# Attention scores in four 64x64 corners of TensorE, keys placed in head slots by strided DMAs

## The edit

The weight columns of queries and keys are reordered once at the start, so that partition 64u + 8d + s of a projection holds channel d of head slot s in half u of the heads, and both sequences of a tile lie side by side in the columns. Projections become one matmul of 128 columns of weights and 256 moving columns for each of plain and half-swapped weights. A score tile becomes four matmuls, each of 64 partitions of queries (one sequence, one half of the heads) into 64 output partitions. `q_bd` gives way to `q_rot`, written by one addition. The eight masked copies on ScalarE give way to eight DMAs per pair of tiles on the sync queue, each from the 16 partitions of one head slot in `k_rot` to the same partitions in `k_bd`; `k_rot` becomes a ring of two. The mask constants go; the rotary tables come in by sixteen small DMAs on ScalarE's queue.

```diff
-        wk = by_row[:, 0:2 * D].rearrange("p (w e) -> p w e", w=2)
-        wq = by_row[:, 2 * D:4 * D].rearrange("p (w e) -> p w e", w=2)
+        kq_cols = by_row[:, 0:4 * D].rearrange("p (c s d) -> p c d s", s=8, d=HD)
+        kq_by_dim = sb("kq_by_dim", [P, 4, D])
+        wk = kq_by_dim[:, 0:2]
+        wq = kq_by_dim[:, 2:4]
         wv = by_row[:, 4 * D:5 * D]
         wo = by_row[:, 5 * D:6 * D]
-        turn_tab = by_row[:, 6 * D:7 * D].rearrange("p (w s) -> p w s", w=2)
+        by_dim = sb("by_dim", [P, D + E + 8])
+        turn_tab = by_dim[:, 0:D].rearrange("p (w s) -> p w s", w=2)
         gate_w = by_row[:, 7 * D:7 * D + E]
...
-        rope_mul = sb("rope_mul", [P, 2, 2, 2, S])
-        rope_sum = sb("rope_sum", [P, 2, 2, S])
-        q_part = sb("q_part", [P, 2, 2, S])
-        k_rot = sb("k_rot", [P, 2, 2, S])[:]
-        k_bd = sb("k_bd", [P, 2, 2, 2, 8, S])
-        q_bd = sb("q_bd", [P, 2, 2, 2, 2, S])
+        rope_mul = sb("rope_mul", [P, 2, 4, S])
+        rope_sum = sb("rope_sum", [P, 4, S])
+        q_part = sb("q_part", [P, 4, S])
+        k_rot = sb("k_rot", [P, 2, 4, S])
+        k_bd = sb("k_bd", [P, 2, 8, 2 * P])
+        q_rot = sb("q_rot", [P, 2, 4, S])
...
+            def place_keys(ii, k):
+
+                if k % 2 == 0 and runs(ii, k, 6):
+                    n = LAP // 2 * ii + (k - 6) // 2
+                    r = (k - 6) // 2 % 2
+                    sp.wait_ge(k_rot_ready, n + 1)
+                    if runs(ii, k, 10):
+                        sp.wait_ge(score_done, 2 * n - 2)
+                    for h in range(8):
+                        sp.dma_start(k_bd[h:P:8, r, h, :],
+                                     k_rot[h:P:8, r].rearrange("p c s -> p (c s)")).then_inc(keys_in[r], 16)
+
...
-                    unit = LAP // 2 * ii + (k - SCORE) // 2
-                    pe.wait_ge(q_bd_ready, 2 * unit + 2)
-                    pe.wait_ge(k_bd_ready, 2 * unit + 2)
+                    pair = LAP // 2 * ii + (k - SCORE) // 2
+                    queries, keys, free = all_counted(pe, pair + 1, 128 * (LAP // 4 * ii + (k - SCORE) // 4 + 1), t)
+                    pe.wait_ge(q_rot_ready, queries)
+                    pe.wait_ge(keys_in[n], keys)
                     if runs(ii, k, SCORE + 1):
-                        pe.wait_ge(shifted, t)
-                    for u in range(2):
-                        nc.tensor.matmul(score_ps[:, u, :],
-                                         q_bd[:, n, h, u].rearrange("p b q -> p (b q)"),
-                                         k_bd[:, n, h, u].rearrange("p h k -> p (h k)"),
-                                         start=True, stop=True).then_inc(score_done, 1)
+                        pe.wait_ge(shifted, free)
+                    for b in range(2):
+                        for u in range(2):
+                            rows_u = slice(64 * u, 64 * u + 64)
+                            last = nc.tensor.matmul(score_ps[64 * b:64 * b + 64, u, :],
+                                                    q_rot[rows_u, n, 2 * h + b, :],
+                                                    k_bd[rows_u, n, :, P * h + 64 * b:P * h + 64 * b + 64],
+                                                    start=True, stop=True)
+                    last.then_inc(score_done, 1)
...
-                        for u in range(2):
-                            for b in range(2):
-                                last = nc.tensor.matmul(
-                                    proj_ps[64 * b:64 * b + 64, 256 * turn + 128 * u:256 * turn + 128 * u + 128],
-                                    w[:, turn, 64 * u:64 * u + 64],
-                                    turned[:, r:r + 2, src, 64 * b:64 * b + 64],
-                                    start=True, stop=True)
+                        last = nc.tensor.matmul(proj_ps[:, 256 * turn:256 * turn + 256], w[:, turn, :],
+                                                turned[:, r:r + 2, src, :], start=True, stop=True)
                     last.then_inc(proj_done, 1)
...
         @program.scalar
         def _(act):
+            for u in range(2):
+                for d in range(HD):
+                    nc.scalar.dma_start(by_dim[64 * u + 8 * d:64 * u + 8 * d + 8, :],
+                                        a["by_row"][d:64:HD, 6 * D:7 * D + E + 8]).then_inc(tab_in, 16)
             act.wait_ge(w_in, 16 * W_LOADS)
...
-            def spread_keys(ii, k, lag, heads):
-
-                n = LAP // 2 * ii + (k - lag) // 2
-                act.wait_ge(k_rot_ready, n + 1)
-                if runs(ii, k, lag + 4):
-                    act.wait_ge(score_done, 4 * n - 4)
-                for h in heads:
-                    last = nc.scalar.activation(k_bd[:, (k - lag) // 2 % 2, :, :, h, :],
-                                                k_rot.rearrange("p u t k -> p t u k"), ACT.Copy,
-                                                scale=head_mask[:, h:h + 1])
-                last.then_inc(k_bd_ready, 1)
...
                     pool.wait_ge(rope_added, n + 1)
-                    if runs(ii, k, 5):
-                        pool.wait_ge(k_bd_ready, 2 * n)
-                    nc.gpsimd.tensor_tensor(k_rot, rope_sum[:], kb_tab[:], ALU.add).then_inc(k_rot_ready, 1)
+                    if runs(ii, k, 7):
+                        pool.wait_ge(keys_in[r], 128 * (LAP // 4 * ii + (k - 3) // 4))
+                    nc.gpsimd.tensor_tensor(k_rot[:, r], rope_sum[:], kb_tab[:], ALU.add).then_inc(k_rot_ready, 1)
...
+            nc.vector.tensor_copy(kq_by_dim[:].rearrange("p w (u d s) -> p (w u) d s", u=2, d=HD), kq_cols).then_inc(d_set, 1)
...
+            dve.wait_ge(tab_in, 16 * 2 * HD)
...
-                        dve.wait_ge(score_done, 4 * n - 4)
-                    for b in range(2):
-                        rows_b = slice(64 * b, 64 * b + 64)
-                        nc.vector.tensor_tensor(
-                            q_bd[rows_b, (k - lag) // 2 % 2, :, :, b, :],
-                            q_part[rows_b].rearrange("p u t k -> p t u k"),
-                            rope_mul[rows_b, 1].rearrange("p u t k -> p t u k"), ALU.add).then_inc(q_bd_ready, 1)
+                        dve.wait_ge(score_done, 2 * n - 2)
+                    nc.vector.tensor_tensor(q_rot[:, (k - lag) // 2 % 2], q_part[:], rope_mul[:, 1],
+                                            ALU.add).then_inc(q_rot_ready, 1)
```

More of the change, by code:

```diff
@@ L126, in flamingo_block @@
         alike = sb("alike", [P, D + E + 2])
-        wk = by_row[:, 0:2 * D].rearrange("p (w e) -> p w e", w=2)
-        wq = by_row[:, 2 * D:4 * D].rearrange("p (w e) -> p w e", w=2)
+        kq_cols = by_row[:, 0:4 * D].rearrange("p (c s d) -> p c d s", s=8, d=HD)
+        kq_by_dim = sb("kq_by_dim", [P, 4, D])
+        wk = kq_by_dim[:, 0:2]
+        wq = kq_by_dim[:, 2:4]
         wv = by_row[:, 4 * D:5 * D]
         wo = by_row[:, 5 * D:6 * D]
-        turn_tab = by_row[:, 6 * D:7 * D].rearrange("p (w s) -> p w s", w=2)
+        by_dim = sb("by_dim", [P, D + E + 8])
+        turn_tab = by_dim[:, 0:D].rearrange("p (w s) -> p w s", w=2)
         gate_w = by_row[:, 7 * D:7 * D + E]
-        kb_col = by_row[:, 7 * D + E:7 * D + E + 4].rearrange("p (w u) -> p w u", w=2)
-        qb_col = by_row[:, 7 * D + E + 4:7 * D + E + 8].rearrange("p (w u) -> p w u", w=2)
+        kb_col = by_dim[:, D + E:D + E + 4].rearrange("p (w u) -> p w u", w=2)
+        qb_col = by_dim[:, D + E + 4:D + E + 8].rearrange("p (w u) -> p w u", w=2)
         bv_col = by_row[:, 7 * D + E + 8:7 * D + E + 9]
@@ L140, in flamingo_block @@
         before = sb("before", [P, 2, P], BF16)
-        head_mask = sb("head_mask", [P, 8])
-        mask_by_b = sb("mask_by_b", [P, 2, 8])
         iota8 = sb("iota8", [P, 4, 2, E])
@@ L148, in flamingo_block @@
         wo_gated = sb("wo_gated", [P, D])
-        qb_tab = sb("qb_tab", [P, 2, 2, S])
-        kb_tab = sb("kb_tab", [P, 2, 2, S])
+        qb_tab = sb("qb_tab", [P, 4, S])
+        kb_tab = sb("kb_tab", [P, 4, S])
         bt_tmp = sb("bt_tmp", [P, 2, S])
@@ L240, in flamingo_block @@
         CHUNKS = T // CH
-        res = k_bd[:].rearrange("p n t u h k -> p (n t u h k)").rearrange("p (r t s d) -> p r t s d", r=4, t=CH, s=2)
+        res = k_bd[:].rearrange("p n h k -> p (n h k)").rearrange("p (r t s d) -> p r t s d", r=4, t=CH, s=2)
         ps = ctx.enter_context(nc.psum_tensor("ps", [P, 8, 512], F32))
@@ L258, in flamingo_block @@
         w_in = sem("weights_in")
+        tab_in = sem("tables_in")
         w_in2 = sem("expert_weights_in")
@@ L278, in flamingo_block @@
         k_rot_ready = sem("k_rot_ready")
-        k_bd_ready = sem("k_bd_ready")
+        keys_in = [sem(f"keys_placed{i}") for i in range(2)]
         q_part_ready = sem("q_part_ready")
-        q_bd_ready = sem("q_bd_ready")
+        q_rot_ready = sem("q_rot_ready")
         score_done = sem("score_done")
@@ L361, in counted, with all_counted @@
             return value
+        def all_counted(engine, *values):
```

(50 more changed lines are left out.)

## What the kernel has to compute

```python
B, S, D = query.shape
H, Hd = (NUM_HEADS, HEAD_DIM)          # 16, 8
scale = Hd ** (-0.5)
def proj(x, W, b):
    y = jnp.einsum('bsd,ed->bse', x, W) + b
    return y.reshape(B, S, H, Hd).transpose(0, 2, 1, 3)
q = proj(query, Wq, bq)
k = proj(key, Wk, bk)
v = proj(value, Wv, bv)
q = q * cos + rotate_half(q) * sin
k = k * cos + rotate_half(k) * sin
attn = jnp.einsum('bhqd,bhkd->bhqk', q, k) * scale
attn_w = jax.nn.softmax(attn, axis=-1)
out = jnp.einsum('bhqk,bhkd->bhqd', attn_w, v)
...
x = x + jnp.tanh(g_xattn[0]) * _L0_xattn_ref(_layernorm(x, axis=-1), ctx_1024, ctx_1024, ...)
x = x + jnp.tanh(g_ffn[0]) * _L0_ffn_ref(_layernorm(x, axis=-1), ...)   # 8 experts, 2 per token
```

## Where the time went without the edit

| | before |
|---|---|
| median of 3 runs | 733.1 us (733.04 to 734.71) |
| span of the profiled execution | 731.8 us |
| PE busy | 622.1 us (85%) |
| DVE busy | 595.7 us (81%) |
| ACT busy | 517.0 us (71%) |
| POOL busy | 484.1 us (66%) |
| key copies on ACT (L691) | 256, 108.4 us, mean 496 ns |
| score matmuls on PE (L495) | 256, 125.4 us, mean 612 ns |
| projection matmuls on PE (L570) | 1024, 71.0 us, mean 281 ns |

### Profiler output for the unedited kernel

The page is one execution under the profiler, slowest core; times in us unless marked ns, Lnnn a source line. Parts: engine busy times, 40 slices in busy tenths (PEclk is TensorE's granted clock), DMA queues, the critical chain, the costliest instruction groups (busy, mean ns, idle before and its releaser), DMA issues.

```text
span 731.8 us, 24017 instructions
## 1 busy us (share of the span) xinstructions
PE 622.1 (85%) x6346; PEld 445.3 (61%) x6347; DVE 595.7 (81%) x1971; ACT 517.0 (71%) x1405; POOL 484.1 (66%) x770
## 2 busy tenths in 40 slices
PE   1799999999999999999999405999999999999500
PEld 0567777777777777777776303666666666666300
DVE  5579999999999999999999553887888878878442
ACT  1799999999999999999997203666666666666400
POOL 6544577788888887888887771655555555546555
PEclk9999999999999999999999656999999999999855
DMA  2311212213113122121100022222222222222199
GB/s 65 99 42 29 63 44 68 64 47 75 51 58 68 43 66 65 47 84 49 36 23 28 30 73 57 80 77 74 80 72 74 76 73 76 79 68 71 45 340 319
DMA packets 63460, 54.50 MB, mean 74 GB/s; under 512 B 9757, under 2 KB 55072, under 8 KB 63409
## 3 DMA queue, kind: packets, MB, share of 16 engines
q1 hardware_dynamic: 54960, 36.95, 18.4%
q0 software_dynamic: 8448, 16.93, 6.7%
HBM read 32.13 MB, written 22.23 MB: 74 GB/s over the span
## 4 chain that ended last, share of the span: by engine, by line
PE 74%; DVE 7%; issue 5%; ACT 5%; DMA 4%; POOL 3%; SPq 1%; DVEq 0%; POOLq 0%; ACTq 0%
PE ps L642 16%; PE ps L495 14%; PE ps L570 8%; PE ps L658 8%; PE ps L508 6%; PE ps L552 4%; PE ps L633 4%; DMA k_bd<-results_by_slot 3%; PE ps L541 3%; PE ps L592 3%; PE ps L625 2%; POOL rows_by_expert L814 2%; PE ps L595 2%; ACT k_bd L691 1%; PE ps L598 1%
## 5 line engine op out<-in xcount | busy, mean ns | idle before, releaser
L888 POOL DMA_INDIRECT results_by_slot<-yw,home_i x136 | 133.1, 978 | 116.4 <-issue 60.9
L814 POOL DMA_INDIRECT rows_by_expert<-routed,place_i x128 | 132.3, 1033 | 33.6 <-issue 29.1
L642 PE MATMUL ps<-w,rows_t 128*128 x272 | 144.6, 614 | 0.0
L495 PE MATMUL ps<-k_bd,q_bd 128*128 128x512 f32 x256 | 125.4, 612 | 0.8 <-DVE probs L995 0.8
L658 PEld LDWEIGHTS ps<-w_sb,act_t 128*128 128x128 f32 x544 | 81.8, 191 | 64.1 <-issue 61.5
L758 ACT ACTIVATE silu<-hid 128x256 f32<-128x256 f32 x136 | 56.7, 417 | 80.3 <-DVE hid L1158 78.8
L691 ACT ACTIVATE k_bd<-k_rot,head_mask 128x256 f32<-128x256 f32 x256 | 108.4, 496 | 0.0
L1158 DVE TENSOR_TENSOR hid<-ps,b 128x512 f32<-128x512 f32 x136 | 93.9, 691 | 7.2 <-PE ps L642 2.7
L658 PE MATMUL ps<-w_sb,act_t 128*128 x544 | 82.9, 275 | 0.0
L508 PEld LDWEIGHTS ps<-ident,probs 128*128 128x128 f32 x512 | 59.9, 141 | 33.7 <-issue 32.7
L988 DVE TENSOR_REDUCE peak<-ps 128x16 f32<-128x1024 f32 x64 | 77.8, 1216 | 3.2 <-PE ps L495 2.9
(11 more groups left out here) (148 smaller groups left out, 1331.0 us busy)
## 6 DMA issues: line engine op xcount, KB each, us to landing
rows<-rows_by_expert SPq DMA_DIRECT2D x136, 65.0 KB, 1.8
k_bd<-results_by_slot SPq DMA_DIRECT2D x16, 512.0 KB, 5.0
x_sb<-in_x SPq DMA_DIRECT2D x64, 64.0 KB
ctx_in<-in_ctx SPq DMA_DIRECT2D x64, 64.0 KB, 1.9
out<-x_sb SPq DMA_DIRECT2D x16, 256.0 KB, 4.4
results_by_slot<-yw,home_i POOLq DMA_INDIRECT x136, 2.6
w<-in_w SPq DMA_DIRECT2D x8, 256.0 KB
b<-in_b SPq DMA_DIRECT2D x8, 256.0 KB
```

What stands on the lines that cost most here:

```text
L495: nc.tensor.matmul(score_ps[:, u, :], q_bd[:, n, h, u].rearrange("p b q -> p (b q)"), k_bd[:, n, h, u].rearrange("p h k -> p (h k)"), star ...
L642: nc.tensor.matmul(ps[:, r, :], rows_t[:, r, :], w01[:, bass.ds(hidden_at, 2 * H)], start=True, stop=True).then_inc(h_done, 1)
L814: nc.gpsimd.indirect_dma_start(out=rows_dram, out_offset=bass.IndirectOffsetOnAxis(ap=place_i[:, r, slot:slot + 1], axis=0), in_=routed[:, ...
L888: nc.gpsimd.indirect_dma_start(out=result_dram, out_offset=bass.IndirectOffsetOnAxis(ap=home_i[:, r, :], axis=0), in_=yw[:, r, :], in_offs ...
```

## Measured

The kernel now needs 2.8% less time.

The changed kernel takes 712.6 us (median of 4 runs, 712.03 to 713.78) against 733.1 us: the ratio is 0.9718, 95% interval 0.9703 to 0.9734. The profiled executions have spans of 712.0 and 731.8 us.

What follows compares the result with a forecast made beforehand. TensorE bounds the attention loop at 5.84 us per tile; relieved to about 5.0, it leaves VectorE binding at 5.5. About 0.28 us saved over 64 tiles is 18 us: 733.1 - 18 = 715 us, range 706 to 726.

Steps and rivals of the forecast that it cites:

- TensorE's terms: Attention loop, per tile: score group 1.81 to about 1.05 us, projections 1.03 to 0.9, TensorE's whole need about 5.0 us.
- The binding engine: Attention loop after the change: VectorE binds, 5.4 us busy per tile plus half of its 0.2 us idle, 5.5.
- the level of the step: Attention loop: one step of 5.84 us per tile before the change, taken for all 64 tiles.
- the sum: Whole attention loop: about 0.28 us less per tile, over 64 tiles 18 us, from 733.1 to 715 us.
- VectorE's saving: VectorE in the attention loop: two additions of 0.42 us per pair become one about as long, 0.2 us saved per tile.
- the sixteen table loads: Start of the kernel: loading the tables may cost up to 1 us.
- The eight key DMAs per pair: Attention loop: about one and a half loop steps before the scores need them, so nothing was counted.
- The ways to slower: Score matmuls in the attention loop: corners fail to overlap fully, about 840 or 728 us; chance of slower 0.09.
- corners on different row halves would not overlap at all: Score group: 8 passes take 3.6 us, 1.7 us more per tile after the projections, about 840 us.
- only the column halves overlap: Score group stays near 1.9 us per tile; projections alone give 2 to 7 us, 728 us in all.

## Review

### Why the prediction was right in its time and wrong in one step

**Cause, shown.** The change is faster because it relieves TensorE, which set the pace of the attention loop. TensorE was busy 99.8% there and needed 5.84 us per tile; with the scores in four corners it needs 5.1. When the same four score matmuls contracted all 128 partitions, so that only the two column halves could overlap, the score group went from 1.02 back to 1.88 us and the kernel took 738.8 us: all of the gain was gone, and 5 us more, though the wide projections, VectorE's single addition and the key DMAs had stayed. Moving the key copies from ScalarE to DMAs in the kernel before changed nothing (733.6 against 733.3 us). With the corners in place and the copies still on ScalarE the kernel took 718.9 us, so 14.4 us need no DMAs, and the DMAs bring the last 6.3.

**TensorE's terms.** The prediction expected about 1.05 us for the corners, from the way that 32-column strips already overlapped in the kernel before, and 0.9 for the projections. Measured were 1.02 and 0.97. It put TensorE's whole need at 5.0 us and it is 5.1. It counted nothing for the groups on either side of the scores, which hold 0.15 us more per tile.

**The binding engine: the step that failed.** The prediction said that VectorE then binds, at 5.4 us busy plus 0.1 idle. The step came out at 5.51 us on average, as forecast, but from about the 17th tile on it is GpSimd that sets it. With the row maximum on VectorE cut by 0.53 us per tile the kernel took 713.8 us, no less than 712.6, and VectorE waited for GpSimd's rstd and q_part. With 0.29 us more for GpSimd per step it took 730.3 us, 17.8 more; the forty tiles from the 17th on took 0.34 us more each, the first sixteen none. The forecast passed over GpSimd, which was 83% busy in the same window; of the rest, most is the gap around its indirect DMAs (0.17 and 0.30 us) and between its small operations, in which it waits for no one. Counted from start to start it goes round in 5.07 us, with 1.9 more at every fourth tile: 5.5, and 5.65 with its small gaps, against a step of 5.63 in that stretch. Between 40 and 80 us, within the first sixteen tiles, GpSimd is only 39 to 51% busy and TensorE is full (39.89 of 40 us); less work for VectorE, in a kernel that also kept the full clock there, shortened the step from 5.37 to 5.14 us. How the two share the limit there is not shown.

VectorE comes so close behind (without GpSimd's query addition the step fell only to 5.42 us, with VectorE 98% busy) that the wrong engine gave the right time. That is luck of this kernel. So is the level of the step: the prediction took one step of 5.84 us for all 64, where the kernel before had 5.75 in the first sixteen and 5.93 in the next forty. And 5.84 less 5.5 is 0.34, or 22 us, where the sum took 0.28 and 18; measured were 0.32 and 20.2.

**VectorE's saving.** Two additions of 0.42 us per pair became one of 0.44, as forecast: 0.2 us per tile. Half of it was given back in another place, which the prediction did not have: the normalisation that writes `routed` (L1014 before, L1021 after) grew from a mean of 393 to 502 ns.

**Where the rest of TensorE's gain went.** Between the first and the last maximum TensorE's busy time fell from 364.3 to 321.1 us, by 43, and the stretch became 20 us shorter. The rest, 23 us, is idle time of TensorE: 26.0 us there instead of 3.1. From 100 us on it is spent almost wholly waiting for VectorE's subtraction of the maxima, which itself goes at GpSimd's pace.

**The start and the small DMAs.** Up to 1 us was allowed for the sixteen table loads; the first score maximum came 1.2 us earlier instead (30.1 against 31.3 us). The eight key DMAs per pair were counted as free. TensorE waited for `k_bd` twice, 3.1 us in all, and not in the rest of the loop.

**The ways to slower.** One was that corners on different row halves would not overlap at all, 840 us. They do. The other was that only the column halves overlap, which the forecast put at 728 us. The kernel that contracts all 128 partitions is that case, and it took 738.8: slower than the kernel before, with 1.88 us for the scores and the same 0.15 us more in the groups beside them. From its own terms (scores 1.9 instead of 1.81, projections 0.1 less) this way would have come out near 733, not 728.

### What to carry to other kernels

When the busiest engine is relieved, rank the others by their time from start to start over one step, issue gaps and rare groups counted, and not by busy share: an engine at 85% can be the full one, and one at 98% can be padded with waits. Do it for each stretch of a pipelined loop: here an engine that sets the pace from the 17th tile on was about half idle in the tiles ahead of it. When an experiment's total fits, look whether each stretch does. Corners of TensorE that overlap pay in proportion (four 64x64 matmuls in 1.02 us for two full ones in 1.81), if the operands are already split that way. A move that frees an idle-enough engine is worth nothing alone and something afterwards: the same DMAs gave 0 us before the corners and 6 us behind them.

### What the runs showed of the hardware

GpSimd's additions lengthen an operation of VectorE that runs beside them. In the changed kernel the operation that writes `routed` takes 0.38 us alone and 0.86 when it starts beside an addition of GpSimd:

```profile
208.53 0.86 DVE L1021 TENSOR_SCALAR routed<-x_sb,mv,rstd 128x256 f32 x1
...
219.79 0.38 DVE L1021 TENSOR_SCALAR routed<-x_sb,mv,rstd 128x256 f32 x1
```

```profile
208.51 0.73 POOL L862 TENSOR_TENSOR q_part<-rope_mul,qb_tab 128x256 f32<-128x256 f32 x1
209.41 1.03 POOL L821 DMA_INDIRECT rows_by_expert<-routed,place_i  x1 [0.17 <-issue]
...
218.70 0.73 POOL L862 TENSOR_TENSOR q_part<-rope_mul,qb_tab 128x256 f32<-128x256 f32 x1
219.60 1.03 POOL L821 DMA_INDIRECT rows_by_expert<-routed,place_i  x1 [0.17 <-issue]
```

The first began 0.02 us after the addition, which ended at 209.24, and ended at 209.39 itself; the second began when the addition was over. With the query addition taken off GpSimd the mean fell from 502 to 418 ns. The Trainium skill, "SBUF — State Buffer", section "SBUF: two separate sides", states that VectorE, in some of its operations, and GpSimd share a port pair that is "an exclusive lock", held for a whole instruction by the one that starts first. The trace agrees: the operation ends 0.15 us after the addition, not in proportion. It goes the other way too: GpSimd's small product `shift` took 0.35 us instead of 0.19 where it started 0.11 us behind the same operation of VectorE, in the kernel with the maximum over half of the keys. The profile counts this wait as busy time. By how much the whole kernel would gain without it was not tried by itself.

The groups on either side of the corners hold a little more: the start-to-start time of the group ahead (L621) is 0.22 us where it was 0.14, and that of the transposes behind (L536) 0.94 where it was 0.87, 0.15 us per tile together. In the kernel whose score matmuls contract all 128 partitions into 64 they are 0.21 and 0.93. That it is the change of the array's layout that costs this was not tried by itself.
